# A Mamba block and a routed FFN on one core: four of eight shared-expert blocks behind the expert loop instead of three

## The chip, the cores and the metric

The kernel runs on one core of one Trainium2 chip. Its engines are TensorE (PE, matmuls into PSUM), VectorE (DVE), ScalarE (ACT), GpSimd (POOL) and SyncE (SP, which here only issues DMAs). Each has its own instruction queue, worked through in the order written; between them they wait on semaphores. The metric is the time of one execution on the device, in microseconds (us).

## The reference

Input is x of 2 x 2048 tokens x 256 channels, so 4096 tokens. In short (`ln` is a layer norm without weights):

```python
x = x + ln(attn_ref(ln(x)))      # Mamba2 (in-projection, scan, gate, out-projection) + MLP + residual
x = x + ln(ffn_ref(ln(x)))
# ffn_ref, with 8 experts of width 176 and a shared expert of width 352:
probs = softmax(xf @ gate_w.T); topk_p, topk_i = top_k(probs, 2)
h = silu(xf @ w1[e].T) * (xf @ w2[e].T); eo = h @ w3[e].T      # experts
y = sum over the two experts of topk_p * eo
sh = silu(xf @ sw1.T) * (xf @ sw2.T) @ sw3.T                   # shared expert
return y + sh
```

The layer norm of the second line needs mean and variance of `y + sh` for each token.

## The kernel before

Tokens stand in 32 tiles of 128, four of which make a block of 512 (`NB` = 8 blocks, `CH` = 4, `TB` = 512). The kernel has four stages.

1. The first part (to about 596 us): Mamba and MLP, block by block. The result stays in SBUF (`xa`, `xa_rest`).
2. Normalization, transposition and gate logits for the FFN, block by block (`turned` buffers `fr[n]`, one for each block: the transposed activations, split in a high and a low part, 8 KB per partition). A normalized copy goes to memory (`normed_x`).
3. The routing. Top-2 of the softmax, ranks of the tokens inside their expert, and the inverse permutation, worked out on VectorE as one-hot matrices (`one_hots(r)`, r = 0 to 3, lines 1234 to 1246, with half of a product done by GpSimd, `times_row`, L1701) and multiplied on TensorE (`inverse(r)`, L751). From the inverse come `gidx`, the rows to gather for each of `SJ` = 72 tiles of one expert's tokens, and `sidx`, the rows to scatter to. Beside the routing run the shared-expert blocks 0 to `HB` - 1, with `HB` = 5. Then comes the expert loop over 72 tiles: gather (GpSimd's queue), transposition (L757), first matmuls (L788), silu, product, transposition (L795), second matmuls (L841), scatter to `routed_y`. `expert_of` reads the expert's number from `eid`.
4. The last stage: shared-expert blocks `HB` to 7 and, for all 32 tiles, the mix of the two experts' rows and the shared expert's, the layer norm and the addition to x.

A shared-expert block q has these parts. On TensorE `halves(q, m)`, m = 0, 1, 2 (the 352 columns of both halves in pieces of 128, 128 and 96; L495 to L497, three passes by high and low parts; 12, 12 and 6 matmuls, since the first half's third piece was done in stage 2), and `down(q)` (24 matmuls, L733, the first twelve into bank `O`, the others into `Y`). On ScalarE `silu_sh(q, m)`, m = 0, 1 (L1503). On VectorE `gate_sh(q, m)` (L1170), whose results `down(q)` waits for. `he_sh` has four places, so `gate_sh` also waits for an earlier `down`. For q < `HB` ScalarE copies the result (`store_sh`, L1511) to `yst`, and SyncE stores it to `shared_y` in memory, two stores a block; `store_sh(q)` waits until the stores of block q - 1 have landed. For q >= `HB` the result is taken out of PSUM by the mix.

Memory. The buffers `fr[0]` to `fr[HB-1]` lie where later `w12_s` (the experts' first weights, 2816 KB in all), `xl` (gathered rows) and `ob` lie. So the load of `w12_s` waits for `halves` of the blocks beneath it (L408 to L410: SyncE, at q = 3, waits for `h2_done` 12, block 3), and the gathers wait for `h2_done` 3 * `HB`.

The last stage in the order of the queues. Tile `s` of it is tile `late(s)` of the input: pairs of tiles in the order of `SEQ` (L358). SyncE loads `yl` (both experts' rows, 256 KB) and, for a tile whose shared result is in memory, `sl` (128 KB), eight tiles ahead; the load of tile s + 8 waits for the square of tile s; output tile s - 6 is stored after it. VectorE: `mix(u)` for a pair of tiles (L1313 from `sl` or L1317 from PSUM, then L1327 with the sum over the row), and `last_adds(g)`, the four additions to x of a group (L1335). ScalarE: `square(s)` with its sum (L1566) and `norm_four(g)` (L1560, four tiles). GpSimd: `last_scales(g)` (L1738 to L1745, eight small instructions), mean and reciprocal deviation of the four tiles of group g, waits for the group's four squares; `norm_four(g)` waits for it, `last_adds(g)` for each normalized tile. `acc` has 12 places for tiles, so `mix` of tile s waits for the addition of tile s - 12.

TensorE's order beside the routing, before the expert loop, ends so:

```python
            halves(3, 0)
            inverse(1)
            down(2)
            halves(3, 1); halves(3, 2)
            inverse(2)
            halves(4, 0)
            down(3)
            halves(4, 1); halves(4, 2)
            inverse(3)
            down(4)
```

VectorE has before its wait for `inverse(3)` the gates to `gate_sh(4, 1)`; then nine small instructions give `gidx` and `sidx`, then comes `gate_sh(4, 2)`. The listing has these names with the line numbers of the profile.

## Time and profile before

| | us |
|---|---|
| median of 3 runs (lowest, highest) | 940.89 (940.15, 943.07) |
| profiled execution, own time | 942.09 |
| span of its profile | 940.0 |
| first shared-expert block starts | 613.9 |
| first expert tile is transposed | 684.4 |
| last stage's first matmul | 872.4 |
| TensorE's last matmul | about 912.8 |

The span is what the profile covers; the execution's own time lies 2.1 us above it. Times in rows count from the span's start. TensorE was busy for 868.4 us, VectorE for 628.9, GpSimd for 564.6 and ScalarE for 418.1. An idle engine costs something only where the chain of waits runs through it, so the table is read with the engines' instructions in order of time. A matmul's row shows its pipelined duration: the distance between two starts, not the duration, is its price in a sequence.

### The profile page before, as it was taken

The page shows a single profiled execution, that of the slowest core. Times are in us where ns is not written, and L with a number is a line of the kernel's source. Part 1 is how long each engine was busy: PE and PEld are TensorE (multiplying, and loading weights), DVE is VectorE, ACT ScalarE, POOL GpSimd, SP SyncE. Part 2 cuts the span into 40 slices and gives each one's busy share as a digit, 9 for nine tenths or more (in the row PEclk, how much of TensorE's full clock was granted, in tenths as well). Part 3 has the DMA queues.
Part 4 walks back from the last instruction along what each step waited for, and adds up shares of the span by engine and source line. Part 5 has one row for each costly group of instructions (what it writes and reads, how often), then busy time and mean ns, then how long its engine had stood idle before and what let it go on. Part 6 is the DMA issues. An engine that isn't in the chain of part 4 may idle for free.

```text
span 940.0 us, 14732 instructions
## 1 busy us (share of the span) xinstructions
PE 868.4 (92%) x4944; PEld 683.5 (73%) x4953; DVE 628.9 (67%) x1369; ACT 418.1 (44%) x844; POOL 564.6 (60%) x704
## 2 busy tenths in 40 slices
PE   3899999999999999999999998999889999999970
PEld 2678778778778778778778777678767777777750
DVE  5997977877977867867867878877413323333486
ACT  2752743743743743733833823631133333333355
POOL 2387397397397496486486386104257777777243
PEclk9999999999999999999999999999999999999995
DMA  7000100100100100100000050431433333323686
GB/s 260 1 1 1 46 1 1 46 1 1 45 1 1 46 1 1 45 1 1 1 2 1 1 182 23 146 73 35 165 104 103 103 100 104 102 100 102 202 267 196
DMA packets 42072, 61.42 MB, mean 65 GB/s; under 512 B 4807, under 2 KB 32295, under 8 KB 41759
## 3 DMA queue, kind: packets, MB, share of 16 engines
q1 hardware_dynamic: 32123, 37.22, 12.4%
q0 software_dynamic: 7056, 19.28, 6.3%
q10 hardware_dynamic: 2836, 4.18, 1.3%
q8 instruction: 33, 0.54, 0.2%
q14 instruction: 24, 0.20, 0.1%
HBM read 37.60 MB, written 23.07 MB: 65 GB/s over the span
## 4 chain that ended last, share of the span: by engine, by line
PE 54%; DVE 18%; POOL 16%; issue 5%; ACT 5%; DMA 1%; SPq 0%; POOLq 0%; DVEq 0%; ACTq 0%
PE W L788 9%; PE W L495 5%; PE W L497 4%; PE W L496 4%; POOL yg L1684 3%; POOL dx L1680 3%; PE Y L841 3%; PE O L841 3%; PE X L488 3%; PE O L733 2%; PE Y L733 2%; DVE g_lo L1077 2%; ACT ygn L1466 2%; PE I L757 2%; DVE mid L1055 2%
## 5 line engine op out<-in xcount | busy, mean ns | idle before, releaser
L788 PE MATMUL W<-w_s,he_sh 128*128 x300 | 101.4, 460 | 1.7 <-ACT he_sh L1539 1.7
L1713 POOL DMA_INDIRECT xl<-normed_x,gidx x75 | 73.6, 982 | 31.6 <-issue 20.7
L1055 DVE TENSOR_TENSOR_SCAN mid<-X,ident 128x512 f32<-128x512 f32 x64 | 77.6, 1220 | 19.4 <-PE X L613 17.6
L1727 POOL DMA_INDIRECT routed_y<-ob,sidx x72 | 71.2, 988 | 28.8 <-issue 19.2
L1466 ACT ACTIVATE ygn<-yg 128x512 f32<-128x512 f32 x32 | 20.2, 631 | 147.8 <-POOL yg L1684 147.8
L1285 DVE TENSOR_TENSOR he_sh<-he_sh,W 128x176 f32<-128x176 f32 x74 | 25.0, 338 | 89.4 <-ACT he_sh L1530 85.8
L495 PE MATMUL W<-split_h,split_w 128*128 128x512 f32 x176 | 80.9, 459 | 0.9 <-DVE partsT L1047 0.3
L1530 ACT ACTIVATE he_sh<-W 128x176 f32<-128x176 f32 x74 | 23.5, 317 | 117.2 <-PE W L788 117.2
L788 PEld LDWEIGHTS W<-w_s,he_sh 128*128 128x128 f32 x300 | 56.6, 190 | 22.2 <-issue 2.4
L497 PE MATMUL W<-split_h,split_w 128*128 128x512 f32 x176 | 69.7, 396 | 0.0
L496 PE MATMUL W<-split_h,split_w 128*128 128x512 f32 x176 | 69.4, 394 | 0.0
L646 PEld LDWEIGHTS Y<-xdt,M 128*128 128x128 f32 x512 | 59.6, 192 | 9.7 <-issue 6.2
L646 PE MATMUL Y<-xdt,M 128*128 128x128 f32 (+1 forms) x512 | 63.1, 277 | 0.1
L1658 POOL TENSOR_TENSOR g_lo<-mid,g_hi 128x512 fp32r<-128x512 f32 x48 | 61.2, 1302 | 1.7 <-ACT g_hi L1440 1.6
L1093 DVE TENSOR_TENSOR S<-S,X 64x256 f32<-64x256 f32 x64 | 26.7, 417 | 33.3 <-POOL S L1670 32.3
L1680 POOL TENSOR_TENSOR dx<-t,dx 128x512 f32<-128x512 f32 x32 | 41.9, 1311 | 10.5 <-DVE t L1102 10.5
L1701 POOL TENSOR_TENSOR val_j<-one_j,val_b 128x1152 bf16<-128x1152 bf16 x4 | 13.1, 3282 | 57.2 <-DVE one_j L1241 57.2
L1598 POOL TENSOR_SCALAR r<-mv 128x1 f32<-128x1 f32 x32 | 7.4, 231 | 66.6 <-DVE mv L967 65.3
L1605 POOL COPY nw<-mvb 128x4 f32<-128x4 f32 x8 | 1.5, 191 | 75.3 <-DVE mvb L872 75.3
L1437 ACT ACTIVATE mid<-W,cs 128x512 f32<-128x512 f32 x64 | 43.4, 678 | 4.0 <-PE W L497 3.3
L1684 POOL TENSOR_TENSOR yg<-dx,sz 128x512 f32<-128x512 f32 x32 | 42.3, 1322 | 2.5
L1069 DVE TENSOR_TENSOR M<-W,mid 128x512 f32<-128x512 f32 x64 | 41.0, 682 | 0.6
(317 smaller groups left out, 2692.8 us busy)
## 6 DMA issues: line engine op xcount, KB each, us to landing
yl<-routed_y SPq DMA_DIRECT2D x32, 256.0 KB, 3.7
xa<-x SPq DMA_DIRECT2D x8, 512.0 KB, 3.9
w_s<-w SPq DMA_DIRECT2D x1, 2816.0 KB, 9.9
mixed_x<-xa SPq DMA_DIRECT2D x5, 512.0 KB, 2.9
xa_rest<-mixed_x SPq DMA_DIRECT2D x5, 512.0 KB, 6.0
shared_y<-yst SPq DMA_DIRECT2D x10, 256.0 KB, 2.1
sl<-shared_y SPq DMA_DIRECT2D x20, 128.0 KB, 4.0
out<-xa_rest SPq DMA_DIRECT2D x20, 128.0 KB, 3.1
```

Source lines behind the costliest of these rows:

```text
L495: pe.matmul(bk[:, :], a, b, start=(k == 0), stop=False)
L496: pe.matmul(bk[:, :], a_lo, b, start=False, stop=False)
L497: mm = pe.matmul(bk[:, :], a, b_lo, start=False, stop=(k == KD - 1))
L646: mm = pe.matmul(Y[:, lo * HD:(lo + n) * HD], M[:, c % 2, h, :], xdt[:, c % 2, lo * HD:(lo + n) * HD], start=True, stop=True)
L788: mm = pe.matmul(bk[:, 0:w], xT[:, k, :], w12_s[:, k, cols], start=(k == 0), stop=(k == KD - 1))
L841: mm = pe.matmul(YO[q % 2][:, 0:DM], heT[:, q % 2, k, :], w3_s[:, bass.ds(e * 2 + k, 1), :].rearrange("p s d -> p (s d)"), start=(k == 0), ...
L1055: dve.tensor_tensor_scan(L[:, h, :], X[(h + 1) % 2][:, :], ident4[:, :, :].rearrange("p c t -> p (c t)"), 0.0, ALU.mult, ALU.add).then_inc ...
L1658: pool.tensor_tensor(g_lo[:, f, :], g32[:, f, :], g_hi[:, f, :].bitcast(F32), ALU.subtract).then_inc(glo_ready, 1)
L1680: pc.link(pool.tensor_tensor(dx[:], t2[:], dx[:], ALU.add))
L1684: pool.tensor_tensor(yg[:], dx[:], sz[:, c, :], ALU.mult).then_inc(yg_ready, 1)
L1713: pool.indirect_dma_start(xl[:, n % XL, :], None, xn_dram, column(gidx, min(n, SJ - 1))).then_inc(s_g[n % XL], 16)
L1727: pool.indirect_dma_start(yr_dram, column(sidx, n), ob[:, n % 4, :], None).then_inc(s_sc[n % 4], 16)
```

## The change

- `HB` is 4: blocks 0 to 3 beside the routing, 4 to 7 in the last stage. 16 tiles instead of 20 have their shared result in memory.
- `fr[4]` gets a place of its own. To make room, `grid` and `dst` lie in the places of `one_s` and `one_j`. `fr[0]` to `fr[2]` now lie under `w12_s`, so its load waits for `h2_done` 9 and is issued at q = 1.
- TensorE: `inverse(2)` ahead of `halves(3, 1)`, `inverse(3)` ahead of `down(3)`. VectorE: `one_hots(3)` follows `one_hots(2)` at once; the gates of block 3 take the places that block 4's had around the indices.
- The last stage: tiles from memory and from PSUM alternate, two pairs and two pairs. The orders of VectorE and ScalarE are written out. `norm_four(g)` now stands after the squares of the first pair of group g + 1, where before, from g = 1 on, it stood after all four of them.

```diff
--- before.py
+++ after.py
@@ -233,14 +233,14 @@
         hs_ = hb[:, 4 * DM:4 * DM + 2 * EI].rearrange("p (a n) -> p a n", a=2)
         he = hb[:, 4 * DM + 2 * EI:4 * DM + 4 * EI].rearrange("p (a n) -> p a n", a=2)
 
-        HB = 5
+        HB = 4
         halved = ctx.enter_context(ExitStack())
 
         def turned(scope, n):
             return scope.enter_context(nc.sbuf_tensor(f"fr{n}", [P, 2 * KD * TB], F32R))[:].rearrange("p (a k n) -> p a k n", a=2, k=KD)
 
-        fr = {n: turned(ctx, n) for n in range(HB, NB)}
-        for n in (1, 2, 3, 4, 0):
+        fr = {n: turned(ctx, n) for n in (5, 6, 7, 4)}
+        for n in range(HB):
             fr[n] = turned(halved, n)
         halved.close()
         w12_s = sb("w12_s", [P, KD, NE * 2 * EI])
@@ -257,14 +257,14 @@
         val_j = sr("val_j", [P, 2, KT1, 2, SJ], BF16)
         RT = [sr(f"RT{q}", [P, NT * NE])[:] for q in range(8)]
         RC = [sr(f"RC{q}", [P, NT * NE])[:] for q in range(5)]
-        grid = sr("grid", [P, SJ * NE])[:]
+        grid = one_s[:].rearrange("p a k m -> p (a k m)").bitcast(F32)[:, 0:SJ * NE]
         posf = sr("posf", [P, 2, NT])
         pos = sr("pos", [P, 2, NT], I32)
         pj = sr("pj", [P, 2, 2 * NT], I32)
         pjb = sr("pjb", [P, 2, 2 * NT], BF16)
         iota_b = sr("iota_b", [P, P], BF16)
         val_b = sr("val_b", [P, 2, 2, NT], BF16)
-        dst = sr("dst", [P, 4, SJ])
+        dst = one_j[:].rearrange("p a k j -> p (a k j)").bitcast(F32)[:, 0:4 * SJ].rearrange("p (q j) -> p q j", q=4)
         dsi = sr("dsi", [P, 2, SJ], I32)
         second_part.close()
 
@@ -355,7 +355,7 @@
             return P if m < SM - 1 else SL
 
         RO = [5, 6, 1, 2, 3, 4, 0, 7]
-        SEQ = [0, 1, 2, 10, 11, 3, 12, 13, 4, 5, 14, 15, 6, 7, 8, 9]
+        SEQ = [0, 1, 8, 9, 2, 3, 10, 11, 4, 5, 12, 13, 6, 7, 14, 15]
 
         def late(s):
 
@@ -405,8 +405,8 @@
             sp.dma_start(w3_s[:], w3[SI:, :].rearrange("(k p) n -> p k n", p=EK)).then_inc(s_w3, 16)
 
             for q in range(HB):
-                if q == 3:
-                    sp.wait_ge(h2_done, 3 * 4)
+                if q == 1:
+                    sp.wait_ge(h2_done, 3 * 3)
                     sp.dma_start(w12_s[:], w12_d[:, :, SH:]).then_inc(s_w12, 16)
                 for b in range(2):
                     t = q * CH + 2 * b
@@ -773,15 +773,11 @@
             halves(3, 0)
             inverse(1)
             down(2)
+            inverse(2)
             halves(3, 1)
             halves(3, 2)
-            inverse(2)
-            halves(4, 0)
+            inverse(3)
             down(3)
-            halves(4, 1)
-            halves(4, 2)
-            inverse(3)
-            down(4)
 
             def first(n, bk, xT, cols, w):
                 for k in range(KD):
@@ -1254,11 +1250,8 @@
             gate_sh(2, 2)
             gate_sh(3, 0)
             one_hots(2)
+            one_hots(3)
             gate_sh(3, 1)
-            gate_sh(3, 2)
-            one_hots(3)
-            gate_sh(4, 0)
-            gate_sh(4, 1)
             dve.wait_ge(inv_done, 2 * NT // KT1)
             rc.mark(dve.tensor_scalar(dst[:, 0, :], I[:, 0:SJ], -2.0 * P, 2.0 * TOK, ALU.mult, ALU.add))
             rc.link(dve.tensor_scalar(dst[:, 1, :], I[:, 0:SJ], 0.0, None, ALU.is_equal))
@@ -1269,7 +1262,7 @@
             rc.link(dve.tensor_scalar(dst[:, 3, :], base[:], -1.0, None, ALU.add))
             rc.link(dve.tensor_tensor(dst[:, 1, :], dst[:, 1, :], dst[:, 3, :], ALU.mult))
             dve.tensor_tensor(sidx[:], dst[:, 2, :], dst[:, 1, :], ALU.add).then_inc(sidx_ready, 1)
-            gate_sh(4, 2)
+            gate_sh(3, 2)
 
             gj = grid.rearrange("p (j e) -> p j e", e=NE)
             link(dve.tensor_tensor(gj, ends.unsqueeze(1).broadcast_to([P, SJ, NE]),
@@ -1334,31 +1327,42 @@
                     dve.wait_ge(nrm_ready, s + 1)
                     dve.tensor_tensor(x1_of(t), x1_of(t), acc[:, s % AL, :], ALU.add).then_inc(out_ready, 1)
 
+            gate_sh(4, 0)
+            gate_sh(4, 1)
+            gate_sh(4, 2)
+            mix(0)
+            mix(1)
             gate_sh(5, 0)
-            mix(0)
-            gate_sh(5, 1)
-            gate_sh(5, 2)
-            mix(1)
-            gate_sh(6, 0)
             mix(2)
             mix(3)
             last_adds(0)
             mix(4)
-            gate_sh(6, 1)
-            gate_sh(6, 2)
+            gate_sh(5, 1)
+            gate_sh(5, 2)
             mix(5)
-            gate_sh(7, 0)
+            gate_sh(6, 0)
             last_adds(1)
             mix(6)
             mix(7)
+            last_adds(2)
+            gate_sh(6, 1)
+            gate_sh(6, 2)
+            mix(8)
+            mix(9)
+            gate_sh(7, 0)
+            last_adds(3)
+            mix(10)
+            mix(11)
+            last_adds(4)
             gate_sh(7, 1)
             gate_sh(7, 2)
-            for g in range(4, NT // CH):
-                last_adds(g - 2)
-                mix(2 * g)
-                mix(2 * g + 1)
-            last_adds(NT // CH - 2)
-            last_adds(NT // CH - 1)
+            mix(12)
+            mix(13)
+            last_adds(5)
+            mix(14)
+            mix(15)
+            last_adds(6)
+            last_adds(7)
 
         @block.scalar
         def _(act):
@@ -1521,9 +1525,6 @@
             silu_sh(3, 0)
             store_sh(2)
             silu_sh(3, 1)
-            silu_sh(4, 0)
-            store_sh(3)
-            silu_sh(4, 1)
 
             def silu(a, n):
                 act.wait_ge(h12_done, n)
@@ -1565,26 +1566,38 @@
                 act.wait_ge(mixed, s + 1)
                 act.activation(yl[:, s % YL, 0:DM], acc[:, s % AL, :], ACT.Square, accum_out=sq5[:, s % AL:s % AL + 1]).then_inc(sq_done, 1)
 
+            def squares(*tiles):
+
+                for s in tiles:
+                    square(s)
+
+            silu_sh(4, 0)
+            silu_sh(4, 1)
             silu_sh(5, 0)
+            squares(0, 1, 2, 3, 4, 5)
+            norm_four(0)
+            squares(6, 7)
             silu_sh(5, 1)
+            squares(8, 9)
             silu_sh(6, 0)
-            square(0)
-            square(1)
-            square(2)
-            square(3)
+            norm_four(1)
+            squares(10, 11, 12, 13)
+            norm_four(2)
+            squares(14, 15)
             silu_sh(6, 1)
-            for g in range(1, NT // CH):
-                for u in range(CH):
-                    square(g * CH + u)
-                    if g == 1 and u == 1:
-                        norm_four(0)
-                if g == 2:
-                    silu_sh(7, 0)
-                    norm_four(1)
-                    silu_sh(7, 1)
-                elif g > 2:
-                    norm_four(g - 1)
-            norm_four(NT // CH - 1)
+            squares(16, 17)
+            silu_sh(7, 0)
+            norm_four(3)
+            squares(18, 19, 20, 21)
+            norm_four(4)
+            squares(22, 23)
+            silu_sh(7, 1)
+            squares(24, 25)
+            norm_four(5)
+            squares(26, 27, 28, 29)
+            norm_four(6)
+            squares(30, 31)
+            norm_four(7)
 
         @block.gpsimd
         def _(pool):
```

## Rows read from the trace of the kernel before

**Rows 1.** Page, part 1: busy us, share of the span, instructions of each engine.
```profile
PE 868.4 (92%) x4944; PEld 683.5 (73%) x4953; DVE 628.9 (67%) x1369; ACT 418.1 (44%) x844; POOL 564.6 (60%) x704
```

**Rows 2.** Stretches: length, busy us by engine (instructions), PEclk, DMA share, GB/s.
```profile
598.00:600.00 2.00, 1.85 (x9) 1.32 (x8) 2.00 (x7) 1.09 (x2) 0.00 (x0) 0.70 0.78 262
...
678.00:680.00 2.00, 2.00 (x6) 1.59 (x5) 1.29 (x5) 0.00 (x0) 1.70 (x2) 0.50 0.06 12
```

**Rows 3.** TensorE in order of time, routing stage: start us, us, [idle before].
```profile
656.04 0.58 PE L495 MATMUL W<-fr,wsh 128*128 128x512 f32 x1
...
673.63 1.18 PE L751 MATMUL I<-val_j,one_s 128*128 128x144 bf16 x16
...
677.46 4.46 PE L733 MATMUL O<-w_sh,he_sh 128*128 128x256 f32 x12 [2.66 <-DVE he_sh L1170]
...
684.36 0.38 PE L757 MATMUL I<-cs,xl 128*128 128x128 f32 x2
```

**Rows 4.** VectorE in order of time, routing stage.
```profile
640.26 3.60 DVE L1239 TENSOR_TENSOR one_s<-pjb,iota_b 128x2048 bf16<-128x2048 bf16 x1
...
650.78 2.29 DVE L1239 TENSOR_TENSOR one_s<-pjb,iota_b 128x2048 bf16<-128x2048 bf16 x1
...
674.84 0.23 DVE L1263 TENSOR_SCALAR dst<-I 128x72 f32<-128x72 f32 x1 [1.72 <-PE I L751]
...
676.73 0.68 DVE L1170 TENSOR_TENSOR he_sh<-hs,X 96x512 f32<-96x512 f32 x1
```

**Rows 5.** GpSimd in order of time, routing stage.
```profile
638.43 3.28 POOL L1701 TENSOR_TENSOR val_j<-one_j,val_b 128x1152 bf16<-128x1152 bf16 x1 [40.69 <-DVE one_j L1241]
...
654.41 3.28 POOL L1701 TENSOR_TENSOR val_j<-one_j,val_b 128x1152 bf16<-128x1152 bf16 x1 [5.92 <-DVE one_j L1241]
```

**Rows 6.** Page, part 6: DMA issues, count, KB each, median us to landing.
```profile
w_s<-w SPq DMA_DIRECT2D x1, 2816.0 KB, 9.9
...
shared_y<-yst SPq DMA_DIRECT2D x10, 256.0 KB, 2.1
```

**Rows 7.** TensorE in order of time, last stage.
```profile
872.37 0.67 PE L495 MATMUL W<-fr,wsh 128*128 128x512 f32 x1
...
883.26 2.86 PE L733 MATMUL O<-w_sh,he_sh 128*128 128x256 f32 x12 [0.72 <-DVE he_sh L1170]
...
888.37 0.59 PE L495 MATMUL W<-fr,wsh 128*128 128x512 f32 x1
...
896.95 2.86 PE L733 MATMUL O<-w_sh,he_sh 128*128 128x256 f32 x12 [1.27 <-DVE he_sh L1170]
```

**Rows 8.** VectorE in order of time, last stage.
```profile
880.58 0.48 DVE L1313 SCALAR_TENSOR_TENSOR acc<-yl,cw,sl 128x256 f32<-128x256 f32 x1 [0.46 <-DMA sl<-shared_y]
...
892.06 1.90 DVE L1335 TENSOR_TENSOR xa_rest<-xa_rest,acc 128x256 f32<-128x256 f32 x4 [3.08 <-ACT acc L1560]
...
929.53 0.87 DVE L1313 SCALAR_TENSOR_TENSOR acc<-yl,cw,sl 128x256 f32<-128x256 f32 x2
...
930.85 0.48 DVE L1327 SCALAR_TENSOR_TENSOR acc<-yl,cw,acc 128x256 f32<-128x256 f32 x1
```

**Rows 9.** ScalarE in order of time, last stage.
```profile
891.44 2.07 ACT L1560 ACTIVATE acc<-acc,r 128x256 f32<-128x256 f32 x4
...
893.40 0.41 ACT L1566 ACTIVATE yl<-acc 128x256 f32<-128x256 f32 x1
...
935.28 2.08 ACT L1560 ACTIVATE acc<-acc,r 128x256 f32<-128x256 f32 x4 [1.44 <-POOL r L1745]
```

**Rows 10.** GpSimd in order of time, last stage.
```profile
899.24 0.19 POOL L1738 TENSOR_SCALAR r<-sm 128x4 f32<-128x4 f32 x1 [1.50 <-ACT yl L1566]
...
902.21 0.19 POOL L1745 TENSOR_SCALAR r<-r 128x4 f32<-128x4 f32 x1
...
906.13 0.19 POOL L1738 TENSOR_SCALAR r<-sm 128x4 f32<-128x4 f32 x1 [3.72 <-ACT yl L1566]
...
909.59 0.43 POOL L1745 TENSOR_SCALAR r<-r 128x4 f32<-128x4 f32 x1
```

## The prediction

> **What bounds the kernel now.** I read the busy shares first, then the chain of waits, then stretches of 20 and 10 us, then each engine's instructions in order of time around the two stages that the change touches. The reader is to see this. TensorE is busy for 92% of the span [rows 1], and through the expert loop (692 to 872 us) the chain is matmuls without a gap, so the loop's length is fixed and only its start can move. Ahead of it, beside the routing, TensorE does five shared-expert blocks back to back up to the fourth inverse; then it stands 2.66 us until VectorE has worked out the indices and the last gate [rows 3, 4], and runs `down(4)`. The first expert tile is turned at 684.36, straight behind it [rows 3], so every matmul taken out in front of that point starts the loop earlier. After the loop the order is another one: TensorE is done at about 912.8 of 940.0, and the end is set by a ring per group of four tiles: squares (ScalarE), scales (GpSimd), normalization (ScalarE), additions and mixes (VectorE). In its steady part the ring takes 6.4 us a group (the groups of four normalizations before the last one start that far apart, four times). So a shared block costs TensorE about 12.2 us in front of the loop and may be free behind it. That is the question.
>
> **Price of a block.** From the first matmul of a `down` to the next `halves` is 5.11 us (24 matmuls); 30 matmuls of `halves` take from 888.37 to the next `down` at 896.95 less 1.27 idle, 7.3 [rows 7]. One block is 12.2 to 12.4 us; twelve matmuls of `halves` are 2.8, six 1.4.
>
> **Routing stage.** Up to `down(2)` nothing changes before 656.4. What decides from here is the one-hots, not the matmuls:
> - `one_hots(2)` starts at 650.78 as before; GpSimd's product of it ends at 654.41 + 3.28 = 657.69 [rows 4, 5]. `inverse(2)` now stands before `halves(3,1)`, so TensorE waits 656.4 to 657.7, ends it at 658.75 (1.0 for 16 matmuls), and `halves(3,1)`, `(3,2)` run to 662.95.
> - `one_hots(3)` follows at once, at 655.65, while GpSimd still multiplies for another 2.0 us. The only such overlap in the trace is the second `one_s`: 3.60 us against 2.29, with GpSimd's product (638.43 + 3.28 = 641.71) running for 1.45 us of it, as if it had waited for that to end [rows 4, 5]. So 2.2 us from 657.69: 659.9 (without the hindrance 657.85). `one_j` follows, GpSimd's product ends 1.35 + 3.28 later: 664.5 (662.55).
> - `inverse(3)` thus starts at 664.55 against 673.7 [rows 3]. If the overlap costs nothing it starts at 663.0, when TensorE is free. I take 664.55, since the one row with an overlap shows it. From there all is as before: 1.0 us of matmuls, nine small VectorE instructions, `gate_sh(3,2)`, `down(3)` [rows 3, 4]. `down(3)` starts 9.2 us earlier than `down(4)` did (bounds 9.2 and 10.8), so does the first gather, and so does the loop.
>
> On the overlap the Trainium skill (SBUF — State Buffer, "Who interferes with whom") says that a VectorE instruction with two SBUF inputs contends with a GpSimd instruction that reads SBUF, and that the shared port is locked and not split. The slow row agrees. By the rule the saving is 9.2, without it 10.8.
>
> Covers and what they are worth. The clock: after the 2.66 us TensorE was at half clock (0.50 in 678 to 680), and the first 12 matmuls of `down` took 4.46 instead of 2.7 to 2.9 us [rows 2, 3, 7]. The same idle time stands before `down(3)`, with two more (1.3 and 1.6 us) just ahead of it, and at 598 to 600 the clock had fallen (a mean of 0.70) after less than 2 us of idle [rows 2]. I keep the 1.8 us of loss as it is; a second dip would add as much, one that falls into the waits would take it away: ±1.8.
> The weight load: SyncE now issues `w12_s` after `h2_done` 9, at about 647.4 instead of 660.6, and the two stores of block 1, ready at 640 and 643, stand behind the wait. The load takes 9.9 us, a store 2.1 [rows 6]: they land at about 659.7, and `store_sh(2)` on ScalarE, with `silu_sh(3,1)` queued behind it, waits from 653.8 for them. The silu is then done at 661. `gate_sh(3,1)` isn't reached by VectorE before 662.6, so this is covered with 1.6 us to spare, and `inverse(3)` doesn't depend on it. Experts' weights are there long before the loop. The Trainium skill (DMA: Bandwidth & Descriptors, "Queues, rings and completion order") says that each DMA engine takes a queue's descriptors in ring order; by it the stores do wait for the whole 2.8 MB, and without it they would land 9 us earlier. The sum is the same by both. The shared buffers for `grid` and `dst`, and the order of the buffers, cost no instruction: zero.
>
> **Last stage**, in us from its first matmul (872.37 before, 863.2 then). Terms: pair mixed 1.72 (929.53 to 931.25), four additions 1.82, gate 0.6 [rows 8]; four normalizations 1.96, two squares and the signal 0.99 (893.40 to GpSimd at 894.39) [rows 9]; a chain of scales 3.16 (899.24 to 902.40) to 3.89 (906.13 to 910.02), taken as 3.5 [rows 10].
> - Tiles 0 and 1 land at 8.2 as before (880.58) [rows 8]. Block 4's gates are over by 8.1 and `down(4)` runs 10.05 to 15.2. Tiles 0 to 3 are mixed by 11.7, the first scales are ready at 16.2 (3.8 in this first chain), tiles 4 to 7 are mixed by 17.2. The first normalization starts at 16.25; before it was at 19.1 (891.44) [rows 9], since it stood behind a silu and squares.
> - From then on ScalarE and GpSimd form a ring: normalization of group g-1 (1.96), the two remaining squares of group g (0.99), scales (3.5), normalization of g: 6.45 to 6.5. The squares of the next pair are taken while GpSimd works. VectorE's work per group is 2 x 1.72 + 1.82 + 0.9 of gates = 6.2, TensorE's 6.1. All three are nearly equal, and the ring is the longest. Two turns are longer: the fourth normalization waits for `silu_sh(7,0)`, which stands behind squares whose mix stands behind block 6's gates (7.5), and the sixth for a mix behind block 7's gates (6.95). Starts: 16.25, 22.75, 29.25, 36.8, 43.3, 50.25, 56.75, 63.15.
> - TensorE: `down(5)` 22.15, `down(6)` 34.25, without a wait worth a row. `silu_sh(7,1)` stands behind the fifth normalization, so the gates of block 7 end at 47.9 and TensorE idles 4.4 us; with the clock down `down(7)` takes 7 us, to 54.9. The last mix would be reached by VectorE at 54.9 anyway: 56.7. No loss.
> - From the last normalization to the end is 4.72 us (935.28 to 940.0) [rows 9]: 67.9. Before it was 67.6. The tail pays for the new order: the last squares stand behind the seventh normalization, where before both ran beside each other.
> Bounds: with 3.16 a chain 65.5, with 3.89 70.6; the memory traffic (yl, sl, out) falls by 4 x 128 KB and no mix after the second waits for it.
>
> **Sum.** Span 940.0 - 9.2 + 0.3 = 931.1. The profiled execution took 942.09, 2.1 outside its span and 1.2 above the median of 940.89; so the median comes to 932.
>
> **Rivals.**
> (A) VectorE sets the last stage's pace: the scales between the squares do what they can, and TensorE and VectorE are fed. For it: VectorE no longer meets a normalization that has just begun. Last mix at 53.7 (7.9 + 16 x 1.72 + 6 x 1.82 + 9 x 0.6 + 2 of early waits), then 8.75 to the end (931.25 to 940.0): 62.5, 5.1 less than before; 926.5. Against: from 16.25 to the last normalization at 57.8 it leaves 5.9 a turn, so chains of 3.0 us, and no row has one.
> (B) The three rings interlock, and each group pays 6.4 and its gates 0.9, as now: 16.25 + 7 x 7.3 + 4.7 = 72, total 936. For it: the orders are fixed, and gates wait for silus behind normalizations. Against: in the walk only two turns do.
> (C) Slower: the round trip of a shared block bounds the last stage. `silu_sh(q,1)` waits behind a normalization which waits for scales, the gate behind it, `down(q)` behind the gate, the mixes behind that, and the clock falls each time. In my walk only block 7 pays this (4.4 + 1.8). If each of the three intervals between `down`s pays it: 12.2 + 6.2 = 18.4, `down(7)` starts at 65.3, its results come at 72.4, mixes, tail 8.75: 83, total 947. It decides once an interval is over 16.4 us (the last mix then ends past 68.0, which uses up the 9.2 us); before, the one full interval was 13.7 (883.26 to 896.95) [rows 7].
> (D) The routing stage gives less: a second clock dip and ScalarE held by the stores, 4 us: 936.
>
> **How the numbers follow.** Forecast 0.50, A 0.14, B 0.16, D 0.08, C 0.08, anything else 0.04. Within 0.3% (2.8 us, what a measurement here can tell from no change) is 938.1 to 943.7: the upper ends of B and D together, 0.11. Slower: C and a little of the rest, 0.09. Faster: 0.80. Range: below, 9.2 becomes 10.8 and the dip vanishes, or A: 926; above B and D: 938. The forecast's own range is 929 to 935.
>
> **What would show it.** Right: `inverse(3)` near 664.5 with `one_s` near 4 us; first expert tile at 675; normalizations 6.5 apart; TensorE idle only before `down(7)`. Wrong: `one_s` of 2.3, ScalarE's `yst` after 660; `down`s more than 13 us apart; a mix that waits for a load; the last matmul after 925.

## The result, and the profile after

| | before | changed |
|---|---|---|
| median, first comparison (4 runs each) | 941.53 us | 930.2 us (929.41 to 932.74) |
| ratio, 95% interval | | 0.9887 [0.9863, 0.9911] |
| the same kernel once more, beside 11 runs of before | 940.89 us | 931.73 us (6 runs), 0.9907 [0.9889, 0.9926] |
| span of the profile | 940.0 us | 928.8 us |

The forecast was 932 with a range of 926 to 938. The kernel is 0.9 to 1.1% faster.

The first view cuts each span in three stretches: from the routing's first VectorE instruction (the copy of the logits out of PSUM) to the first expert tile's transposition, the expert loop, and the last stage. The columns are the length, the busy us of TensorE's matmuls, its weight loads, VectorE, ScalarE and GpSimd, each with its number of instructions, TensorE's granted clock (1.00 is its level of 2.4 GHz, 0.50 that of 1.2 GHz), the DMA share and GB/s. The kernel before:

```profile
614.04:684.36 70.32, 67.66 (x339) 55.48 (x340) 48.16 (x81) 13.21 (x21) 18.95 (x9) 0.98 0.28 89
684.36:872.37 188.01, 185.54 (x886) 139.32 (x884) 55.55 (x146) 66.32 (x224) 138.03 (x142) 1.00 0.31 102
872.37:940.00 67.63, 37.66 (x164) 29.83 (x162) 46.05 (x137) 33.38 (x102) 25.13 (x65) 0.82 0.71 227
```

The changed kernel:

```profile
611.86:674.70 62.84, 57.35 (x285) 46.58 (x286) 48.02 (x78) 10.81 (x17) 20.05 (x11) 0.95 0.31 94
674.70:862.76 188.06, 185.56 (x886) 139.28 (x884) 55.59 (x146) 66.32 (x224) 136.91 (x141) 1.00 0.31 101
862.76:928.80 66.04, 49.29 (x218) 39.98 (x216) 47.13 (x140) 34.55 (x104) 22.90 (x65) 0.92 0.70 225
```

The 11.2 us of the spans are four numbers. The stretch before the routing, in which no instruction was changed, was 2.2 us shorter (614.04 against 611.86). The routing stage became 7.5 us shorter, the loop stayed (+0.05), and the last stage, though 54 matmuls were added to it and TensorE's busy time rose from 37.7 to 49.3 us, became 1.6 us shorter.

**The routing stage after.** TensorE in order of time (the rows that answer to [rows 3]):

```profile
655.66 1.16 PE L751 MATMUL I<-val_j,one_s 128*128 128x144 bf16 x16 [1.44 <-POOL val_j L1714]
...
662.44 1.16 PE L751 MATMUL I<-val_j,one_s 128*128 128x144 bf16 x16 [1.39 <-POOL val_j L1714]
666.26 5.49 PE L733 MATMUL O<-w_sh,he_sh 128*128 128x256 f32 x12 [2.66 <-DVE he_sh L1166]
671.54 3.32 PE L733 MATMUL Y<-w_sh,he_sh 128*128 128x256 f32 x12
674.70 0.38 PE L757 MATMUL I<-cs,xl 128*128 128x128 f32 x2
```

`inverse(2)` and `inverse(3)` both wait for GpSimd's product, as forecast, and `inverse(3)` starts 50.6 us after the routing's first instruction, where it was 59.6 before: 9.0 us of the forecast 9.2. Then 1.5 us are lost again. `down(3)` and the way to the transposition take 8.44 us, where `down(4)` took 6.90 [rows 3], since the clock was down longer (stretches as in [rows 2]):

```profile
662.00:664.00 2.00, 1.16 (x16) 1.00 (x16) 0.36 (x2) 0.00 (x0) 0.29 (x1) 1.00 0.00 0
664.00:668.00 4.00, 1.74 (x4) 1.48 (x5) 3.66 (x13) 0.00 (x0) 2.03 (x1) 0.73 0.00 0
668.00:672.00 4.00, 4.00 (x11) 3.10 (x11) 0.22 (x2) 0.00 (x0) 2.84 (x3) 0.50 0.35 98
```

VectorE in the same stretch ([rows 4] of before) shows why the inverses wait. The fourth `one_s` begins while GpSimd's product of the third one-hots (652.24, 3.28 us) still runs, and takes 4.20 us instead of 2.29:

```profile
648.60 2.29 DVE L1235 TENSOR_TENSOR one_s<-pjb,iota_b 128x2048 bf16<-128x2048 bf16 x1
...
653.47 4.20 DVE L1235 TENSOR_TENSOR one_s<-pjb,iota_b 128x2048 bf16<-128x2048 bf16 x1
657.59 1.34 DVE L1237 TENSOR_TENSOR one_j<-pjb,iota_b 128x1152 bf16<-128x1152 bf16 x1
```

652.24 + 3.28 = 655.52, and from there to the next instruction at 657.59 are 2.1 us, about as much as the 2.2 us from the undisturbed `one_s` at 648.60 to its successor. GpSimd's rows:

```profile
652.24 3.28 POOL L1714 TENSOR_TENSOR val_j<-one_j,val_b 128x1152 bf16<-128x1152 bf16 x1 [5.93 <-DVE one_j L1237]
659.01 3.28 POOL L1714 TENSOR_TENSOR val_j<-one_j,val_b 128x1152 bf16<-128x1152 bf16 x1 [3.50 <-DVE one_j L1237]
```

**The last stage after.** ScalarE's normalizations ([rows 9] of before), with what each waited for; where nothing stands, ScalarE came to them from other work:

```profile
878.13 2.08 ACT L1561 ACTIVATE acc<-acc,r 128x256 f32<-128x256 f32 x4 [0.16 <-POOL r L1758]
...
885.17 2.08 ACT L1561 ACTIVATE acc<-acc,r 128x256 f32<-128x256 f32 x4 [0.85 <-POOL r L1758]
...
891.46 2.08 ACT L1561 ACTIVATE acc<-acc,r 128x256 f32<-128x256 f32 x4 [1.24 <-POOL r L1758]
...
918.21 2.07 ACT L1561 ACTIVATE acc<-acc,r 128x256 f32<-128x256 f32 x4 [1.29 <-POOL r L1758]
...
924.08 2.07 ACT L1561 ACTIVATE acc<-acc,r 128x256 f32<-128x256 f32 x4 [3.00 <-POOL r L1758]
```

Six of the eight wait for GpSimd's scales (the fourth and the sixth don't), which is the ring of the forecast. The starts of all eight, from the stage's first matmul:

| | 1 | 2 | 3 | 4 | 5 | 6 | 7 | 8 | stage |
|---|---|---|---|---|---|---|---|---|---|
| before | 19.07 | 27.17 | 33.58 | 40.18 | 46.59 | 53.0 | 59.41 | 62.91 | 67.6 |
| forecast | 16.25 | 22.75 | 29.25 | 36.8 | 43.3 | 50.25 | 56.75 | 63.15 | 67.9 |
| changed | 15.37 | 22.41 | 28.7 | 36.09 | 42.38 | 49.28 | 55.45 | 61.32 | 66.0 |

TensorE's `down`s ([rows 7] of before) start at 10.0, 22.2, 34.3 and 47.2; only the last waits, and its twelve matmuls then take 2.86 us, so the clock had not fallen:

```profile
884.91 2.76 PE L733 MATMUL O<-w_sh,he_sh 128*128 128x256 f32 x12
...
897.07 2.76 PE L733 MATMUL O<-w_sh,he_sh 128*128 128x256 f32 x12
...
909.92 2.86 PE L733 MATMUL O<-w_sh,he_sh 128*128 128x256 f32 x12 [3.32 <-DVE he_sh L1166]
```

### The profile page after: what moved, and what is told of

Its sections match the earlier page's. It is cut to its first block, busy times and chain, and to the rows that moved or that the text cites. A ratio compares the mean times of both kernels' runs of the same rounds, so it can differ in the third digit from the quotient of the medians.

```text
span 928.8 us, 14732 instructions
## 1 busy us (share of the span) xinstructions
PE 866.1 (93%) x4952; PEld 682.1 (73%) x4953; DVE 630.7 (68%) x1369; ACT 416.6 (45%) x842; POOL 562.2 (61%) x704
## 3 DMA queue, kind: packets, MB, share of 16 engines
q1 hardware_dynamic: 31003, 36.18, 12.2%
## 4 chain that ended last, share of the span: by engine, by line
PE 49%; POOL 17%; DVE 15%; ACT 6%; issue 5%; DMA 1%; SPq 0%; POOLq 0%; DVEq 0%; ACTq 0%
PE W L784 10%; PE W L495 4%; PE W L497 4%; PE W L496 4%; POOL dx L1693 3%; POOL yg L1697 3%; PE Y L837 3%; PE O L837 3%; PE X L488 3%; DVE g_lo L1073 2%; ACT ygn L1470 2%; PE I L757 2%; POOL xdt L1656 2%; POOL S L1683 2%; POOL dx L1686 2%
## 5 line engine op out<-in xcount | busy, mean ns | idle before, releaser
L784 PEld LDWEIGHTS W<-w_s,he_sh 128*128 128x128 f32 x300 | 56.6, 190 | 22.2 <-issue 2.4
L646 PEld LDWEIGHTS Y<-xdt,M 128*128 128x128 f32 x512 | 59.6, 192 | 10.3 <-issue 6.2
## 6 DMA issues: line engine op xcount, KB each, us to landing
w_s<-w SPq DMA_DIRECT2D x1, 2816.0 KB, 10.9
```

Source lines behind the costliest of these rows:

```text
L646: mm = pe.matmul(Y[:, lo * HD:(lo + n) * HD], M[:, c % 2, h, :], xdt[:, c % 2, lo * HD:(lo + n) * HD], start=True, stop=True)
L784: mm = pe.matmul(bk[:, 0:w], xT[:, k, :], w12_s[:, k, cols], start=(k == 0), stop=(k == KD - 1))
```

## The experiments

Each kernel was timed beside the kernel before; ratios are to it, with a 95% interval. The changed kernel has 0.9887 [0.9863, 0.9911] and 0.9907 [0.9889, 0.9926]. Profiles of kernels with the same code up to the routing reach it anywhere from 610.1 to 615.3 us (table under e10), so effects of 1 to 3 us are read from the stages of the profiles, of which there is one for each kernel. "Routing" is the time from the routing's first VectorE instruction to the first expert tile, "stage" the last stage. These too vary with nothing changed in them: the routing took 61.3 to 62.8 us (changed, e1, e2, e6, e10), the stage 65.3 to 66.6 (changed, e3, e5, e7, e10).

**e1, the old place of the normalizations.**

```diff
+            squares(6, 7)
             norm_four(0)
-            squares(6, 7)
...
+            squares(10, 11)
             norm_four(1)
-            squares(10, 11, 12, 13)
+            squares(12, 13)
...
```

> The changed kernel, but in the last stage each norm_four(g) stands again behind all four squares of group g+1; VectorE's order, SEQ and HB stay. Ring theory (the scales between the squares let GpSimd's chain run beside VectorE's mixes, a turn is 1.96 + 0.99 + scales): here each turn waits for additions, both mixes and their squares, 6.4 us plus the gates in it, so about 7.1 instead of 6.56; the first normalization starts near 18.3 instead of 15.4 us after the stage's first matmul, the last two are 3.5 apart instead of 5.9: 2 to 4 us slower than the changed kernel, 932.5 to 934. Rival (VectorE's or TensorE's own work, or the loads, set the pace): no difference, within 1 us.

Measured: 934.72 us, 0.9929 [0.9901, 0.9957], 0.7 above the expected range; stage 68.6 instead of 66.0. The first normalization starts at 17.7, the turns between the first seven are 6.4 to 7.8 (7.1 on average, 17.72 to 60.46), the last 3.5. None of the first seven waits for GpSimd now; ScalarE meets scales that are long ready:

```profile
881.48 2.06 ACT L1561 ACTIVATE acc<-acc,r 128x256 f32<-128x256 f32 x4
...
889.10 2.06 ACT L1561 ACTIVATE acc<-acc,r 128x256 f32<-128x256 f32 x4
...
895.50 2.06 ACT L1561 ACTIVATE acc<-acc,r 128x256 f32<-128x256 f32 x4
```

The ring theory holds, and so do its numbers for the turns. At the fifth normalization this kernel is 3.6 us behind the changed one, at the seventh 5.0, and its short last turn gives 2.4 back. The new place is worth 2.6 us in this kernel by these two profiles, and 2.0 against the longest stage (66.6) that the changed orders showed.

**e2, 45 of block 4's 54 matmuls left out of the last stage.** The kernel leaves their products out of the result; signals, gates and mixes stay.

```diff
+                if q == 4 and (cols.stop - cols.start) != SL + NE:
+                    return pe.matmul(bk[:, :], wsh[:, 0, 0, cols], fr[q][:, 0, 0, :], start=True, stop=True)
...
-                    for m in range(SM):
+                    for m in range(SM if q != 4 else 1):
...
-                                       start=(m == 0), stop=(m == SM - 1))
+                                       start=(m == 0), stop=(q == 4 or m == SM - 1))
```

> The changed kernel, but of block 4, the one moved behind the expert loop, TensorE does only 5 matmuls of 30 in halves and 4 of 24 in down; the rest of that block's products is left out, all signals, silus, gates and mixes stay. It takes some 10 us of TensorE's work out of the last stage. Ring theory: TensorE has slack there, the last stage (66.0 us) shrinks by 0 to 1.5 us, since only the wait of the third and fourth mix for down(4) goes. Rival (TensorE bounds the last stage, the block was only moved from one bound stage to another): 8 to 10 us less.

Measured: 931.27 us, 0.9892 [0.987, 0.9914], as with the whole block. Its profile has a stage of 68.2 us, 2.1 more than the changed kernel's, where 0 to 1.5 less were expected. It is the profile of the slowest of the five executions (936.04; the others took 930.4 to 931.7), so the 2.1 us are not the kernel's usual stage. TensorE now stands 7.31 us before `down(5)` and comes back at half clock. It starts `down(5)` 21.6 us into the stage, only 0.5 earlier than the changed kernel, since it waits for VectorE's gate there. VectorE comes to the first mixes 4.8 us earlier and waits there for `sl` of the first, second and fourth tile (2.26, 2.06 and 0.69 us); these four tiles are all mixed only 0.25 us later than in the changed kernel. So the block was free in this stage: 8 to 10 us less would have shown in the median, and TensorE doesn't bound the stage. The small loss I had not expected, and one profile doesn't settle what made it.

```profile
869.98 1.03 PE L735 MATMUL O<-w_sh,he_sh 128*128 128x256 f32 x4
...
887.38 5.49 PE L735 MATMUL O<-w_sh,he_sh 128*128 128x256 f32 x12 [7.31 <-DVE he_sh L1168]
```

**e3, matmuls in TensorE's three waits beside the routing.** `warm(n)` is n matmuls of 128x512 into a bank whose content is no longer needed.

```diff
             down(2)
+            warm(5)
             inverse(2)
             halves(3, 1)
             halves(3, 2)
+            warm(5)
             inverse(3)
+            warm(10)
             down(3)
```

> The changed kernel with 20 matmuls more, whose result nobody reads, in the three waits of TensorE beside the routing: 5 before inverse(2), 5 before inverse(3), 10 before down(3). Theory (the fallen clock is what makes down(3) and its surroundings take 8.44 instead of 5.1 us, since TensorE idled 1.44, 1.39 and 2.66 us): the clock stays up, the first expert tile comes 3.3 us earlier, 926.9 in all. Rival (down(3) is slow for another reason, or the added matmuls delay the inverses): between 0 and +1.5 us.

Measured: 927.47 us, 0.9857 [0.9835, 0.988], where 926.9 was expected. Routing 59.7 instead of 62.8. `inverse(3)` starts 50.6 us after the routing's first instruction, as in the changed kernel, and from there:

```profile
662.32 1.16 PE L751 MATMUL I<-val_j,one_s 128*128 128x144 bf16 x16 [0.23 <-POOL val_j L1723]
...
666.14 2.86 PE L733 MATMUL O<-w_sh,he_sh 128*128 128x256 f32 x12 [0.29 <-DVE he_sh L1175]
668.84 2.76 PE L733 MATMUL Y<-w_sh,he_sh 128*128 128x256 f32 x12
671.44 0.39 PE L757 MATMUL I<-cs,xl 128*128 128x128 f32 x2
```

The granted clock of the stretches that had 0.73 and 0.50 in the changed kernel:

```profile
664.00:668.00 4.00, 3.71 (x17) 2.78 (x17) 3.66 (x13) 0.00 (x0) 2.04 (x1) 1.00 0.01 4
668.00:672.00 4.00, 3.83 (x19) 3.10 (x17) 0.14 (x1) 0.14 (x1) 2.92 (x4) 1.00 0.34 98
```

5.3 us instead of 8.44 for the same work, with the clock up all the time: the fallen clock is shown as the cause of 3.1 us. Which of the three waits had to be filled is not shown, since all three were filled at once.

**e4, the new place of the normalizations in the kernel before.**

```diff
                 for u in range(CH):
                     square(g * CH + u)
-                    if g == 1 and u == 1:
-                        norm_four(0)
+                    if u == 1 and g == 2:
+                        silu_sh(7, 0)
+                    if u == 1:
+                        norm_four(g - 1)
                 if g == 2:
-                    silu_sh(7, 0)
-                    norm_four(1)
                     silu_sh(7, 1)
-                elif g > 2:
-                    norm_four(g - 1)
```

> The kernel before (five blocks beside the routing, three behind), with one edit: norm_four(g) stands after the first two squares of group g+1 instead of after all four. Ring theory: turns of 6.2 to 6.5 instead of 6.41 to 6.6, but the last squares then stand behind the seventh normalization, so the last turn takes 5.9 instead of 3.5 us: last stage 67.6 plus or minus 1, total 940.5 plus or minus 1.5; so this placement alone brings nothing and the gain needs the block moved. Rival (the new placement is itself worth what the last stage gained or more): 2 to 4 us faster than before.

Measured: 942.78 us, 1.0025 [1.0013, 1.0038]: slower, by 2.4 us. Stage 70.0 instead of 67.6. Expected were 940.5 and 67.6, within 1.5 and 1 us; both lie above, by 0.8 and 1.4. Four of the first six turns are about as expected (6.1 to 6.5), but the second and third take 7.4 and 7.5, and the last 5.9 instead of 3.5. That VectorE's order, written for the old places, makes the two long turns is my reading and not shown. Alone this edit loses; in the changed kernel, beside VectorE's new order and the alternating pairs, it gains (e1). No run separates those two.

**e5, all of the third and fourth one-hots' products on VectorE.**

```diff
+                if r >= 2:
+                    dve.wait_ge(valb_ready, 2)
+                    dve.tensor_tensor(val_j[:, r % 2, :, 1, :], one_j[:, r % 2],
...
-            for r in range(2 * NT // KT1):
+            for r in range(2):
                 times_row(r)
```

> The changed kernel, but VectorE also does GpSimd's half of the product for one_hots(2) and one_hots(3), 1.36 us each. Theory (the fourth one_s takes 4.20 us because it waits for GpSimd's product to end): one_s takes 2.3 us again, one_hots(2) ends 6.3 us after its start, one_hots(3) at 12.5 us, against 13.7 until GpSimd's last product now; inverse(3) starts 1.2 us earlier relative to the stage's start, TensorE's waits before both inverses shrink to about 1 us each: 1.2 us faster than the changed kernel, and up to 1.8 more if the clock then falls later: 927 to 929. Rival (one_s is slow for another reason, its place behind val_j or the memory it lies in): one_s stays at 3.6 to 4.2, and VectorE's two products more cost 1.5 us: 931.5.

Measured: 930.88 us, 0.9891 [0.9865, 0.9917]. The median says no difference. In the profile VectorE's rows show the fourth `one_s` undisturbed:

```profile
652.07 1.35 DVE L1245 TENSOR_TENSOR val_j<-one_j,val_b 128x1152 bf16<-128x1152 bf16 x1
653.34 2.29 DVE L1235 TENSOR_TENSOR one_s<-pjb,iota_b 128x2048 bf16<-128x2048 bf16 x1
655.54 1.35 DVE L1237 TENSOR_TENSOR one_j<-pjb,iota_b 128x1152 bf16<-128x1152 bf16 x1
```

and `inverse(3)` starts 13.3 us after `inverse(1)` instead of 14.6: the 1.3 us are there. The routing took 60.0 us, 1.2 less than e10's, in which the way from `down(3)` to the first tile was nearly as long (6.85 against 6.98). It is shown that GpSimd's product made `one_s` long; that this is worth 1.2 us in the total is not, within the spread of four runs (927.3 to 931.7; expected were 927 to 929).

**e6, the last four squares ahead of the seventh normalization.**

```diff
-            squares(26, 27, 28, 29)
+            squares(26, 27, 28, 29, 30, 31)
             norm_four(6)
-            squares(30, 31)
             norm_four(7)
```

> The changed kernel, but the squares of tiles 28 to 31 all stand before norm_four(6), in the last turn only. Theory (the tail pays for the new order: the last turn takes 5.9 us, since GpSimd's last scales wait for squares behind the seventh normalization): norm_four(6) starts 0.7 us later, the last scales are ready 2.1 us earlier, the stage ends 2.0 us earlier, 928.2. Rival (the end is set by the stores or by additions of group 6, which then come later): within 0.5 us of the changed kernel or slower.

Measured: 930.25 us, 0.9889 [0.9859, 0.9919], where 928.2 was expected. Stage 64.2 instead of 66.0; the last two normalizations start at 56.0 and 59.5 instead of 55.45 and 61.32:

```profile
908.18 2.06 ACT L1561 ACTIVATE acc<-acc,r 128x256 f32<-128x256 f32 x4
915.59 2.06 ACT L1561 ACTIVATE acc<-acc,r 128x256 f32<-128x256 f32 x4
919.09 2.07 ACT L1561 ACTIVATE acc<-acc,r 128x256 f32<-128x256 f32 x4 [1.44 <-POOL r L1757]
```

Part of that is not of the edit. The sixth normalization, ahead of it, already started at 48.6 instead of 49.3, and in e3, whose last stage is the changed kernel's, at 48.6 too. From the sixth normalization to the end are 15.6 us against 16.8 in both: the edit gave 1.1 us here, where 2.0 were worked out, since the last mix waited 0.8 us for `down(7)`, which a fall of the clock had slowed (4.54 us for its first twelve matmuls). The median shows nothing: its four runs lie 6.2 us apart.

**e7, the experts' weights loaded after the stores of block 1.**

```diff
-                if q == 1:
+                if q == 2:
                     sp.wait_ge(h2_done, 3 * 3)
```

> The changed kernel, but SyncE loads the experts' weights at q = 2, behind the stores of block 1, instead of at q = 1 ahead of them. Theory (the 9.7 us that ScalarE waits for these stores in the routing stage lie beside VectorE's one-hots and cost nothing): the wait goes, silu_sh(3,1) comes earlier, the time stays within 0.7 us of 930.2. Rival (ScalarE's wait delays gate_sh(3,1) or down(3)): 1 to 2 us faster.

Measured: 934.32 us, 0.991 [0.9881, 0.9938], 4.1 us above the changed kernel where at most 0.7 were expected; two of the five executions took 930.6 and 930.9. There is no gain, and in the profile nothing of the 4 us lies where the edit is: it has the same routing (62.5 against 62.8) and the same stage (66.0), and reached the routing 3.4 us later, at 615.27. ScalarE's wait of 9.7 us is gone, but `silu_sh(3,1)` starts 46.4 us after the routing's first instruction as before: it waits for `halves(3,1)`, which now stands behind `inverse(2)`. So the wait for the stores was covered twice, by this and by VectorE's one-hots.

**e8, the three edits together** (e5, e3 with 3, 3 and 10 matmuls, e6).

> The changed kernel with three edits together: GpSimd's products of one_hots(2) and (3) on VectorE, 16 matmuls into a bank that nobody reads in TensorE's three waits (3, 3 and 10), and the squares of tiles 28 to 31 before norm_four(6). If the three causes are separate, their gains add up: 1.2 + 3.3 + 2.0 less than the changed kernel, 923.7. Rival (the clock's and the one-hots' gain are the same one, or an earlier loop makes the tail wait for something else): 925 to 927.

Measured: 927.54 us, 0.9855 [0.983, 0.988]. This expectation (923.7; its rival 925 to 927) was wrong: it is no faster than e3 alone. Routing 58.37 against 62.84: the 4.5 us expected there. But the stage took 66.6 instead of 64.0. Two waits came up that the changed kernel hides. The fourth tile's `sl` landed later (VectorE waits 0.76 us for it), and so the first normalization starts at 16.2 and the sixth at 50.4, 1.1 later than in the changed kernel. And with the last squares ahead of `norm_four(6)`, that normalization waits for the last mix, and this one for `down(7)`, which after a wait of 4.31 us ran mostly at half clock (5.13 us); from the sixth normalization to the end are 16.3 us, against 16.8 without the edit and 15.6 in e6. In e9, which has the same last stage, TensorE and VectorE show it:

```profile
905.83 5.49 PE L740 MATMUL O<-w_sh,he_sh 128*128 128x256 f32 x12 [3.78 <-DVE he_sh L1182]
911.11 2.97 PE L740 MATMUL Y<-w_sh,he_sh 128*128 128x256 f32 x12
```

```profile
911.46 0.87 DVE L1331 SCALAR_TENSOR_TENSOR acc<-yl,cw,O 128x256 f32<-128x256 f32 x2 [0.89 <-PE O L740]
...
914.22 0.87 DVE L1331 SCALAR_TENSOR_TENSOR acc<-yl,cw,Y 128x256 f32<-128x256 f32 x2 [0.95 <-PE Y L740]
```

The first mix of the two waits 0.89, the second 0.95 us more; in the changed kernel neither waits.

**e9, e8 with matmuls in two waits ahead of the routing too.**

```diff
                     turn_block(0)
+                    pe.wait_ge(t2_done, NB * CH)
+                    for u in range(8):
+                        pe.matmul(Y[:, :], wout_r[:, 0, 0, 0:P], wout_r[:, 0, 0:2, :].rearrange("p k n -> p (k n)"), start=True, stop=True)
...
+                if n == 3:
+                    pe.wait_ge(o_used, NB * CH)
+                    for u in range(5):
+                        pe.matmul(O[:, :], wsh[:, 0, 0, 0:P], fr[RO[0]][:, 0, 0, :], start=True, stop=True)
```

> The combined kernel of e8 with 13 more matmuls that nobody reads, ahead of the routing: 8 before the last transposition of the first part, where TensorE waits 2.9 us for ScalarE, and 5 before the turn of the fifth block of the normalization stage, where it waits 1.3 us for VectorE. Theory (what separates the executions' start of the routing stage, 610.1 to 615.3 us, is how often the clock falls at 585 to 605 us): the routing stage starts at 610 to 612 in every execution, the times lie closer together, and the median is 925 to 927. Rival (the spread comes from elsewhere, or the added matmuls hold up the transpositions): 927.5 or more, with the same spread.

**e10, the changed kernel again**, unchanged, beside e9.

> The changed kernel once more, beside e9 on the same chip, for the spread of its times. By the clock theory its executions lie 2 to 3 us apart, around 930.5, and its profile shows the routing stage's start between 610 and 615 us, with the rest as in the first profile: first expert tile 62 to 63 us after it, last stage 66.0. Rival (the 2.2 us by which the changed kernel's first profile reached the routing earlier belong to the change): it starts at 611.9 again and never at 614 or later.

Measured: e9 926.18 us (925.26 to 926.63, 5 runs), 0.9841 [0.9821, 0.986], the lowest median of the study; e10 931.73 us (931.27 to 933.83, 6 runs). e9's runs lie 1.4 us apart, e10's 2.6, those of the kernel before on the same chip 5.0 (938.65 to 943.64). e9's median is as expected; that every execution of it starts the routing at 610 to 612 us, one profile (611.8) can't show. What the 13 added matmuls themselves give is not shown either: e8, without them, has runs 1.0 us apart and 0.9855 [0.983, 0.988], and six kernels without them had a clock of 1.00 at 585 to 605 us too. e10's profile has a routing of 61.3 us where 62 to 63 were expected, since the clock cost less before the first tile (6.85 us from `down(3)` on, against 8.44), and a stage of 66.6 where 66.0 was expected, with `down(7)` at half clock (5.49 us) after a wait of 3.59. What the profiles of all kernels say of the way to the routing, where only e9's instructions differ:

| profile | clock 20 to 100 us | clock 585 to 605 us | routing starts |
|---|---|---|---|
| e6, e5 | 1.00 | 1.00 | 610.1, 610.5 |
| e3, e9, changed, e8, e10 | 0.98 | 1.00 | 611.7, 611.8, 611.9, 612.0, 612.1 |
| e1 | 0.98 | 0.92, one fall | 612.7 |
| e4 | 1.00 | 0.88, one fall | 612.9 |
| before | 0.98 | 0.83, two falls | 614.0 |
| e2, e7 | 0.96 | 0.83, two falls | 615.0, 615.3 |

The start follows the clock. The stretch 585 to 590 of the kernel before, and of the changed kernel:

```profile
585.00:590.00 5.00, 5.00 (x26) 4.35 (x25) 3.92 (x9) 3.93 (x6) 0.00 (x0) 0.66 0.38 131
```

```profile
585.00:590.00 5.00, 4.65 (x35) 4.30 (x36) 4.79 (x12) 4.20 (x7) 0.00 (x0) 1.00 0.37 130
```

So the 2.2 us between the two first profiles go with falls of the clock and not with the change: kernels that share the changed kernel's code up to there start anywhere from 610.1 to 615.3. e10's rival, that they belong to the change, did start at 612.1 as the first time and is refuted by e2, e6 and e7, not by e10 itself.

## Why the prediction was right

- **The block moved from where TensorE bounds to where it doesn't.** Right, and shown from both sides: the loop starts earlier by what the routing stage lost, and e2 gains nothing by leaving most of the block's matmuls out. A rival is untested: the new order beside the routing with all five blocks kept there. By an estimate from the rows it could have given at most 4.3 us of the 7.5, since TensorE stood only 2.66 us in that stage before (70.32 less 67.66 busy) and its fallen clock cost 1.6.
- **Routing: 9.2 us.** The mechanism was exact: `inverse(3)` came 9.0 us earlier by the routing's clock, both inverses waited for GpSimd (1.44 and 1.39, forecast 1.3 and 1.6), `one_s` took 4.20. (The forecast set out from 673.7 for the old `inverse(3)`, where the row has 673.63; that is 0.1 of the 9.2.) The Trainium skill (SBUF — State Buffer, "Who interferes with whom") states that a VectorE instruction with two SBUF inputs contends with a GpSimd instruction that reads SBUF, and that the shared port is an exclusive lock. The trace agrees: 4.20 us beside GpSimd's product and, in e5 without it, 2.29.
- **The clock's loss of 1.8 us, kept as it was.** Mis-sized in the first profile: measured against e3's 5.30 us with the clock up, the loss was 1.6 before (6.90), 3.1 in the changed kernel (8.44) and 1.6 in e10 (6.85), the same code. The ±1.8 held both. Net of it the routing gave 7.5 and, against e10, 9.1 us.
- **The stores behind the weight load.** Right: `store_sh(2)` waited 9.7 us, the slowest store took 11.4 us to land, forecast 12, and e7 shows it costs nothing. The Trainium skill (DMA: Bandwidth & Descriptors, "Queues, rings and completion order") states that each DMA engine takes a queue's descriptors in ring order. The trace fits: the load, issued at 645.21, took 10.9 us to land, and ScalarE was released by the stores at 656.91, 0.8 us after it.
- **Last stage +0.3 us.** Measured -1.6 and, in e10, -1.0. The ring and its longer turns (to the fourth normalization, 7.4, and to the sixth, 6.9) were as walked through. TensorE waited before the last `down` only, for 3.3 us instead of 4.4, and the clock stayed up where the walk had it fall; the walk counted no loss from either. The mis-sized term is the chain of scales, 2.9 to 4.0 us, 3.24 on average. The six that a normalization waits for took 19.7 us together, where I had taken 3.8 for the first and 3.5 for the others, 21.3: that is 1.6 of the 1.9 us.
- **The rivals.** A (VectorE paces the stage) would have given 62.5, B (rings interlock) 72; it was 66.0. A needed chains of 3.0 us throughout; two of eight were that short (2.95 and 2.88). e1 is B made on purpose, and its turns were 7.1. C, the slower one, needed 16.4 us between `down`s; they were 12.2, 12.2 and 12.9. D's second fall of the clock came as one longer fall, 1.5 us.
- **That the sum hit** 932 against 930.2 owes something to chance: it had 1.5 us too few lost to the clock and 1.9 too many in the last stage, which nearly cancel, and the first profile gained 2.2 in the first part, which no forecast could have.

## What to carry to other kernels

Work of the bounding engine that must be done anyway can be free in a stage that is bound by a ring of small instructions between other engines; price both stages by their own last waits. In such a ring the place of one instruction in one queue decides, and what it is worth depends on the neighbours' orders: alone it cost 2.4 us, beside them it gained 2.6. When idle gaps of 1 to 3 us stand before matmuls on the chain, try filling them with matmuls that nobody reads; here that was worth 3 us. Before a gain of 1 to 2 us in a stage is credited to an edit, look whether the stage was already ahead where the edit begins, as it was in e6.

## What the runs showed of the hardware that I had not expected

- The same gap is not always followed by a fall of the clock. After 2.66 us before the last `down` of the routing the first twelve matmuls took 2.87 us (e4), 4.22 (e5), 4.41 (e10), 4.46 (before), 4.51 (e6) or 5.49 us (changed, e1, e2, e7). Before `down(7)` a gap of 3.3 us was followed by 2.86 (changed), 4.17 (e5) and 4.50 (e7). With nothing changed in the code up to there, the way from that `down` to the first expert tile took 8.44 and 6.85 us (changed, e10), or 6.90 and 5.30 (before, e4), between the levels of 2.4 and 1.2 GHz.
- The `one_s` that found GpSimd's product running ended as if it had begun at that product's end; its record shows it as busy all the time, 4.20 us instead of 2.29. A long duration in a busy list can be a wait.
- Taking 45 matmuls out of a stage in which TensorE had slack made it no shorter; in the one profile, of the slowest execution, it was 2.1 us longer, with the clock at half after a gap of 7.31 us.
